# Retention with 16 heads and a mixture of experts: the scores ahead of the state matmuls on TensorE, the masks ahead of the state operation on VectorE

## The edit

On TensorE `scores(t, p)` now stands ahead of `state_update(t, p)`. On VectorE `mask(t, p)` now stands ahead of `state(t, p)`. No instruction is added, removed or resized; each keeps its own waits.

```diff
@@ tensor engine
             def step(t, p):
                 if not last_tile(t):
                     project(t + 1, 1 - p)
+                scores(t, p)
                 state_update(t, p)
-                scores(t, p)
                 stages(b_first, t)
                 if not near_end(t):
                     transpose_in(t + 2, p)
                 stages(b_stage, t)
                 outputs(t, p)
@@ vector engine
             def step(t, p):
+                mask(t, p)
                 state(t, p)
-                mask(t, p)
                 if not last_tile(t):
                     keys(t + 1, 1 - p)
```

## What the kernel has to compute

```python
# x: (4, 1024, 128), 16 heads of 8 columns
h = _layernorm(x, axis=-1) * (1 + ca) + sa
q, k, v = ((h @ W.T).reshape(b, t, 16, 8) for W in (W_q, W_k, W_v))
decay = where(diff >= 0, gammas[:, None, None] ** maximum(diff, 0), 0.0)   # diff = i - j
attn = einsum('bihd,bjhd->bhij', q, k) * decay[None] / sqrt(8)
y = einsum('bhij,bjhd->bihd', attn, v)
yn = (y - mean) / sqrt(var + EPS)          # mean and var over tokens, per head
x = x + ga * ((yn * gn_weight + gn_bias) @ W_o.T)
# then: layernorm, router with top 2 of 8 experts, the experts, layernorm, residual
```

## Baseline

| | |
|---|---|
| median of 3 executions | 468.87 us (468.81 to 479.14) |
| the profiled execution | 469.44 us |
| its span | 467.6 us |
| PE busy, whole span | 366.4 us (78%) |
| VectorE (DVE) busy | 276.1 us (59%) |
| ScalarE (ACT) busy | 190.3 us (41%) |
| GpSimd (POOL) busy | 246.4 us (53%) |
| PE busy from 30 to 60 us | 26.42 us, at a granted clock of 1.00 |
| PE busy from 120 to 150 us | 29.55 us, at a granted clock of 0.79 |
| PE busy from 210 to 240 us | 14.95 us, at a granted clock of 0.63 |

### Its profile

The page is one execution under the profiler, slowest core; times in us unless marked ns, Lnnn a source line. Parts: engine busy times, 40 slices in busy tenths (PEclk is TensorE's granted clock), DMA queues, the critical chain, the costliest instruction groups (busy, mean ns, idle before and its releaser), DMA issues.

```text
span 467.6 us, 12684 instructions
## 1 busy us (share of the span) xinstructions
PE 366.4 (78%) x4576; PEld 304.3 (65%) x4576; DVE 276.1 (59%) x853; ACT 190.3 (41%) x486; POOL 246.4 (53%) x259
## 2 busy tenths in 40 slices
PE   4798869989999799996361006999999999998930
PEld 2566657767777587765351005999999999994410
DVE  4473684475467455666637802766777767770494
ACT  1333222536243451524250102655666666650153
POOL 3353233243228851587147770776777777773173
PEclk9999989999589685998555556999999999999885
DMA  8300000000001000011002832777787888842933
GB/s 303 94 2 4 3 1 3 2 3 4 1 1 43 30 26 1 16 36 47 1 28 73 259 123 51 220 230 229 233 239 228 259 236 261 238 156 74 262 100 112
DMA packets 40526, 49.48 MB, mean 106 GB/s; under 512 B 4363, under 2 KB 33039, under 8 KB 40354
## 3 DMA queue, kind: packets, MB, share of 16 engines
q1 hardware_dynamic: 33490, 39.20, 28.9%
q0 software_dynamic: 4544, 8.47, 5.2%
q10 hardware_dynamic: 2448, 1.20, 0.9%
HBM read 37.10 MB, written 12.67 MB: 106 GB/s over the span
## 4 chain that ended last, share of the span: by engine, by line
PE 61%; POOL 16%; DVE 10%; issue 6%; DMA 3%; ACT 3%; DVEq 0%; ACTq 0%; SPq 0%; POOLq 0%
PE SCORES L835 15%; POOL dispatch L455 11%; PE SCORES L716 6%; PE bank L823 4%; PE bank L824 4%; PE bank L825 4%; PE SCORES L689 4%; DVE PR L969 3%; POOL rstd L406 3%; PE bank L704 2%; PE bank L702 2%; PE bank L700 2%; PE bank L672 2%; PE SCORES L811 2%; PE SCORES L720 2%
## 5 line engine op out<-in xcount | busy, mean ns | idle before, releaser
L426 POOL TENSOR_TENSOR Qm<-QK,CONST 128x640 f32<-128x640 f32 x32 | 49.5, 1548 | 76.5 <-ACT QK L514 76.4
L471 POOL DMA_INDIRECT returned<-h,DEST x78 | 77.3, 991 | 19.6 <-issue 18.7
L628 ACT ACTIVATE yn<-bank,EW 128x256 f32<-128x256 f32 x156 | 61.5, 474 | 41.1 <-PE bank L825 41.1
L835 PE MATMUL SCORES<-EW,yn 128*128 128x128 f32 x624 | 77.6, 277 | 0.1
L455 POOL DMA_INDIRECT dispatch<-ROWS,SLOT x64 | 64.4, 1006 | 23.1 <-issue 17.9
L835 PEld LDWEIGHTS SCORES<-EW,yn 128*128 128x128 f32 x624 | 73.8, 193 | 0.8 <-ACT yn L628 0.3
L976 DVE SCALAR_TENSOR_TENSOR STATE<-bank,CONST 128x256 f32<-128x256 f32 x32 | 15.5, 483 | 61.2 <-PE bank L704 61.0
L716 PE MATMUL SCORES<-PR,V 64*32 64x64 f32 x2048 | 40.5, 233 | 13.8 <-DVE PR L969 13.8
L823 PE MATMUL bank<-ROW_HI,W_HI 128*128 128x256 f32 x156 | 47.8, 306 | 1.1 <-DVE ROW_LO L1197 1.1
L406 POOL TENSOR_TENSOR rstd<-var,minus_half 128x8 f32<-128x8 f32 x12 | 21.0, 1747 | 51.7 <-DVE var L897 51.6
L716 PEld LDWEIGHTS SCORES<-PR,V 64*32 64x32 f32 x2048 | 32.8, 114 | 22.0 <-DVE PR L969 18.8
(11 more groups left out here) (198 smaller groups left out, 738.0 us busy)
## 6 DMA issues: line engine op xcount, KB each, us to landing
EW<-experts SPq DMA_DIRECT2D x39, 578.0 KB
IN<-dispatch SPq DMA_DIRECT2D x39, 130.0 KB
X<-x SPq DMA_DIRECT2D x4, 512.0 KB, 9.5
PR<-returned SPq DMA_DIRECT2D x8, 256.0 KB, 3.7
EW<-returned SPq DMA_DIRECT2D x8, 256.0 KB, 4.9
out<-X SPq DMA_DIRECT2D x8, 256.0 KB, 2.3
returned<-h,DEST POOLq DMA_INDIRECT x78
CONST<-consts SPq DMA_DIRECT2D x1, 1180.0 KB, 8.4
```

The costliest lines, as they stand in the source:

```text
L426: nc.gpsimd.tensor_tensor(slots(Qm[p][:, :]), QK[p][:, 0:P].unsqueeze(1).broadcast_to((P, HPG + 1, P)), slots(const("queries")), ALU.mult) ...
L471: nc.gpsimd.indirect_dma_start(returned, bass.IndirectOffsetOnAxis(DEST[p][:, n:n + 1], 0), RES[p][:, n * P:(n + 1) * P], None, bounds_che ...
L628: nc.scalar.activation(HID[f][:, :], bank[f][:, 0:SLOTS], ACT.Gelu, bias=EW[r][:, FF + FC * P + f:FF + FC * P + f + 1]).then_inc(hid_ready, 1)
L835: last = mm(bank[6 + p][:, n * P:(n + 1) * P], HID[f][:, n * P:(n + 1) * P], EW[r][:, FF + f * P:FF + (f + 1) * P], start=(f == 0), stop=( ...
```

## Expected

The prediction took TensorE as the limit in undisturbed tile-phase steps and GpSimd's scatters from 195.26 us; recovering 11 of 13.5 us of waits gave 468.9 - 11 = 457.9, expected 458 us, 8 times in 10 between 451 and 466.

## Measured

The edit saved 3.1% of the run time.

| | before | changed |
|---|---|---|
| median | 468.84 us (467.98 to 479.14, 4 executions) | 453.14 us (451.86 to 456.19, 4 executions) |
| ratio | | 0.9686, 95% interval 0.9634 to 0.9738 |
| the profiled execution | 469.44 us | 453.67 us |
| its span | 467.6 us | 451.8 us |
| granted clock, whole span | 0.864 | 0.862 |

The account below looks back on a forecast made before the run.

Parts of the forecast that it names:

- TensorE stops once, 0.59 us: In an undisturbed step of the tile phase, TensorE idles once, 0.59 us ahead of the outputs, which read the masked scores.
- gain per undisturbed step: In the tile phase, an undisturbed step falls from 5.5 to about 4.9 us with the scores first.
- The masks start 0.80 us behind the scores, and VectorE's state operation comes late enough: On VectorE, masks start 0.80 us after scores; the state operation runs 47.56 to 48.04 us, before the last output matmuls.
- The emptied outputs are there before the scores want them: In an undisturbed step, the previous tile's outputs are emptied at 44.91 us, before the scores' new place at 45.47.
- strongest way to a slower kernel: In steps with stages, scores wait for late queries or emptied outputs, plus half clock; eight steps losing 1.2 us: about 478 us.
- 11 us of 13.5 us come back, 458 us: Over the tile phase, 11 us of the outputs' 13.5 us of waits in 20 places return: 468.9 - 11 = 457.9.
- The two deductions: From the 13.5 us: waits behind GpSimd's scatters from 195.26 us gain nothing; long waits behind other VectorE work partly stay.

## Afterwards

### Why the prediction was right, and where it was mis-sized

**The main cause.** The kernel went from 468.84 to 453.14 us. Before, TensorE issued the state matmuls (1.25 us) and then the scores, and stood still until VectorE had masked them. With the scores first it runs the state matmuls during the masks. An undisturbed step fell from 5.50 to 4.58 us, and over the tile phase 15.5 us of pauses at the output matmuls went away: 10.4 us as idle time ahead of them and 5.1 us inside them. When the chain went over to GpSimd's scatters at the end of the tile phase the kernel was 14.2 us ahead, and at the end of the span 15.8 us. That the cover is what counts, and not which matmuls come early, is shown by a kernel that kept state before scores on both engines and moved the next tile's projection and transpose instead: its steps took 4.67 us, and it ran in 458.9 to 461.0 us at granted clocks of 0.852 to 0.856, where the kernel before took 467.5 to 474.1 us at 0.860 to 0.866. The cover must not bring a wait of its own: with the projection alone moved there, the wait for the masks was gone too, but TensorE then waited 0.51 us for ScalarE, the steps took 5.28 us, and at a like clock the time was that of the kernel before (466.69 and 466.71 us at 0.866).

**"TensorE stops once, 0.59 us": right in kind, too small.** The term that the prediction mis-sized is its gain per undisturbed step: it expected a fall from 5.5 to about 4.9 us, and measured were 4.58 us. It read the pause off the idle time ahead of the 64 output matmuls. These read the masks in two halves, and TensorE paused again for the second half, 0.26 us that the row counts as busy (1.18 us to the next matmuls, 0.92 without the pause; the second 32 matmuls started at 48.86 us, behind the end of the masks at 48.81). The remaining 0.66 us lie between the transpose and the outputs (0.92 us from start to start before, 0.26 us in the changed kernel), a little more than the 0.59 us in the bracket, which counts from the modelled end of a pipelined matmul. Together they are 0.92 us, half as much again as forecast.

**"The masks start 0.80 us behind the scores, and VectorE's state operation comes late enough": right.** The masks started 0.80 us behind the scores, the state operation ran at 44.14 to 44.61, and the output matmuls that need it began at 45.18 without a wait.

**"The emptied outputs are there before the scores want them": right but for the last tile.** There the scores waited 2.9 us for outputs that ScalarE emptied late, behind a stage that had waited for GpSimd, and GpSimd's queries came hardly sooner. The prediction's strongest way to a slower kernel (late queries or emptied outputs, and half clock behind the added pause) was thus real, also in its second half, as that step went on at a granted clock of 0.57 instead of 1.00. But it came in one step and not in eight, and it cost the kernel nothing, since GpSimd's scatters set the end of that stretch anyway.

**"11 us of 13.5 us come back, 458 us": the direction and range held, the sum was 5 us short.** The prediction took 11 us off, out of 13.5 us of waits of the outputs for the masks. Of these open pauses 10.4 us came back; the hidden second pause, worth 5.1 us over the phase, was missing from the sum. The two deductions were sound. The longest wait, behind other VectorE work, stayed (3.3 us, before up to 3.8). Nothing was won behind the start of GpSimd's scatters of the second batch: a lead of 14.2 us there, 13.9 us at their end. What the prediction did not say is that steps with attention matmuls between scores and outputs would gain nothing: 5.50 us before and 5.47 us after, since eight such matmuls, 0.99 us from their start to the outputs, had filled the pause already. This did not spoil the sum, as those steps had no wait in the total that the prediction started from.

**Both halves of the change are needed.** The prediction took them together and did not say which did the work. With the scores first on TensorE alone the kernel took 477.54 us, beside 467.46 us for the kernel before (at like clocks 6 to 8 us more), and steps took 5.82 us: VectorE stood at its state operation until the state matmuls were through, with the scores ready behind it, and the masks started 2.37 us behind the scores instead of 0.80. The Trainium skill, page "PSUM — Partial Sum Buffer", section "Engine vs sequencer instructions", says that VectorE's queue is strictly first in, first out; the trace agrees, with 3.75 us of waiting at the state operation. With the order on VectorE alone the steps stayed at 5.50 us, since the masks had never waited for the state operation; that order only makes the other one pay.

**How to look for it.** The Trainium skill, page "Perfetto Trace Analysis", section "Optimization Strategy", asks to find the gaps on the limiting engine and the semaphore that each waits on, and then to make that dependency start sooner or complete faster. The traces here bear this out. The gap closed by the first of the two: the time from scores to masks stayed 0.80 us, but the scores start 1.25 us earlier in the step, ahead of the state matmuls, which then fill the gap.

**What stays open.** Between the start of the last scatters (238.28 us before, 224.38 us after) and the first expert the lead grew from 13.9 to 15.0 us. This lies in two of GpSimd's scatters, which took 1.47 and 1.68 us before and 0.96 and 1.02 us after; why they did, and whether the change has to do with it, is open. The 0.8 us behind them were not traced. Nor was it settled why executions of the kernel before range from a granted clock of 0.822 to 0.891, while the eight of the changed one lie between 0.859 and 0.869: against the two fastest of the kernel before (456.69 and 460.55 us at 0.885 and 0.882) its median beside them, 453.97 us, is only 1.0% lower. And it is open whether the order on VectorE alone, which took 476.27 us with undisturbed steps of unchanged length, makes stretches at half clock likelier.

### What to carry to other kernels

When TensorE makes something that another engine must work on before TensorE can go on, issue it first and put independent matmuls behind it, enough to last until that work is done (here the scores, the state matmuls and the transpose keep TensorE busy for 2.13 us from the start of the scores, and both masks are done 2.09 us behind it, so the cover is just long enough, by 0.04 us). Then look at the other engine's order: it must reach that work before anything that waits for the filler, or the reordering makes the kernel slower. A pause can lie inside a group of many small instructions; compare how long the group takes in a step where its inputs are surely there.

### What the runs showed of the hardware

- A step of the same instructions took 5.50 us at a granted clock of 1.00 and 8.65 us at 0.50, less than twice as long. VectorE's operations keep their length (the two masks 1.29 us at either level), and the matmuls' time does not quite double either (the three pairs of state matmuls 1.25 and 2.17 us).
- Executions of one and the same kernel, the one before, took 456.69 us at a mean granted clock of 0.885 and 487.43 us at 0.822. These 30.7 us are twice the gain of this change, so medians of few executions need the length of undisturbed steps, and executions at like clocks, beside them.
